# A two-layer transformer with routed experts: the eight shared-expert steps placed ahead of the routed expert blocks

## What was changed

All eight shared steps run ahead of the blocks, on all engines, and SyncE fetches their operand there. The loop behind the blocks holds the combines (VectorE) and the stores (SyncE) alone. The work, its shapes and the buffers are the same.

```diff
@@ SyncE
             fetch(0)
+            with sp.Fori(1, NS) as step:
+                fetch_shared(step)
             sp.wait_ge(maxed, 16 * NS)
...
             load_block(2, 0)
-            fetch_shared(FRONT)
...
                 store_block(j, j % 2)
-            fetch_shared(FRONT + 1)
...
-            with sp.Fori(0, (NS - FRONT - 1) // 2 - 1) as i:
-                for u in range(2):
-                    fetch_shared(FRONT + 2 * i + u + 2)
-                    store(2 * i + u, u)
-            fetch_shared(NS - 1)
-            with sp.Fori((NS - FRONT - 1) // 2 - 1, NS // 2) as i:
+            with sp.Fori(0, NS // 2) as i:
                 for u in range(2):
                     store(2 * i + u, u)
@@ VectorE
-            shared(0)
+            with dve.Fori(0, NS) as s:
+                shared(s)
...
-            dve.wait_ge(y_used, FRONT)
-            shared(FRONT)
+            dve.wait_ge(y_used, NS)
             for s in range(2):
-                shared(FRONT + 1 + s)
                 combine(s, 0, s)
-            with dve.Fori(1, (NS - FRONT - 1) // 2) as i:
-                for u in range(2):
-                    shared(FRONT + 1 + 2 * i + u)
-                    combine(2 * i + u, i, u)
-            with dve.Fori((NS - FRONT - 1) // 2, NS // 2) as i:
+            with dve.Fori(1, NS // 2) as i:
                 for u in range(2):
                     combine(2 * i + u, i, u)
@@ ScalarE
             shared(0)
+            with act.Fori(1, NS) as s:
+                shared(s)
...
-            with act.Fori(FRONT, NS) as s:
-                shared(s)
@@ TensorE
             shared(0)
-            pe.wait_ge(y_used, FRONT)
-            pe.wait_ge(bias_added, FRONT)
+            with pe.Fori(1, NS) as s:
+                shared(s)
+            pe.wait_ge(y_used, NS)
+            pe.wait_ge(bias_added, NS)
...
-            pe.wait_ge(yb_done, BLOCKS)
-            with pe.Fori(FRONT, NS) as s:
-                shared(s)
```

More of the change, by code:

```diff
@@ L50 @@
 EARLY, EARLY1 = 12, 8
-FRONT = 1
 def build(nc, x, wqkv0, wout0, wg0, w_exp0, b_exp0, wqkv1, bqkv1, wout1, bout1, wgate1, bgate1, pos_bias,
```

## The computation

```python
def _L1_ffn_ref(x, gate_w, gate_b, w1, b1, w2, b2, ws1, bs1, ws2, bs2):
    E, K, HID = (8, 2, 512)
    xf = x.reshape(-1, DIM)
    logits = xf @ gate_w + gate_b
    top_w, top_i = jax.lax.top_k(logits, K)
    gw = jax.nn.softmax(top_w, axis=-1).astype(xf.dtype)
    combine = (gw[:, :, None] * jax.nn.one_hot(top_i, E, dtype=xf.dtype)).sum(axis=1)
    out = jnp.zeros_like(xf)
    for e in range(E):
        h = jax.nn.gelu(xf @ w1[e] + b1[e], approximate=False)
        out = out + combine[:, e:e + 1] * (h @ w2[e] + b2[e])
    shared = jax.nn.gelu(xf @ ws1 + bs1, approximate=False) @ ws2 + bs2
    return (out + shared).reshape(orig_shape)
...
xn = _layernorm(x, axis=-1)
x = x + _L1_attn_ref(xn, ...) + _L1_ffn_ref(xn, ...)
```

## The kernel as it stood

| | |
|---|---|
| time, median of three | 1176.01 us |
| lowest, highest | 1164.77, 1181.48 us |
| span of the profiled execution | 1300.2 us |
| granted TensorE clock, mean over the span | 0.851 |
| busy: PE, DVE, ACT, POOL | 943.5, 667.1, 368.1, 330.5 us |
| DMA | 113.41 MB, mean 87 GB/s |

### Its profile

One profiled execution on the slowest core, in us unless ns is written; L12 is line 12 of the kernel. 1 busy time (PEld: TensorE's weight loads), 2 busy tenths in 40 slices (PEclk: granted clock), 3 DMA queues, 4 the chain that ended last, 5 costly groups with the idle time before them and its releaser, 6 DMA issues.

```text
span 1300.2 us, 25545 instructions
## 1 busy us (share of the span) xinstructions
PE 943.5 (73%) x9002; PEld 647.8 (50%) x9002; DVE 667.1 (51%) x2325; ACT 368.1 (28%) x691; POOL 330.5 (25%) x341
## 2 busy tenths in 40 slices
PE   4876778767544888898989888652288999984056
PEld 2444445444342566665656566431156888862034
DVE  5866766674434667777767777730161222210034
ACT  2443434332111323333223323110033333330021
POOL 5311222126722203112121202257500000037700
PEclk9977888787775899999979999875599999996578
DMA  7633333322243112121212123011113666632112
GB/s 222 175 87 94 109 109 109 103 78 75 65 120 95 57 43 75 30 69 32 65 32 65 41 80 64 22 55 53 37 47 90 190 193 192 192 110 60 52 38 65
DMA packets 127358, 113.41 MB, mean 87 GB/s; under 512 B 10781, under 2 KB 110824, under 8 KB 124232
## 3 DMA queue, kind: packets, MB, share of 16 engines
q1 hardware_dynamic: 121032, 99.84, 27.1%
q0 software_dynamic: 6272, 12.86, 3.6%
HBM read 70.63 MB, written 37.83 MB: 83 GB/s over the span
## 4 chain that ended last, share of the span: by engine, by line
PE 29%; issue 29%; DVE 16%; another core or an unknown queue 11%; DMA 6%; SPq 4%; POOL 3%; ACT 1%; DVEq 0%; POOLq 0%; ACTq 0%
PE psN L1388 4%; PE psN L1728 3%; DMA tables<-in_L_ffn_w 3%; PE psS L1554 3%; DVE psS L894 2%; PE psS L1695 2%; PE psN L1704 2%; PE psS L1551 2%; PE psS L1718 1%; PE psS L1540 1%; DVE wide_all L881 1%; DVE psS L892 1%; DVE xn L668 1%; POOL rstd L486 1%
## 5 line engine op out<-in xcount | busy, mean ns | idle before, releaser
L1388 PE MATMUL psN<-wide_all,vpad 128*32 128x256 f32 (+1 forms) x2048 | 134.8, 367 | 31.3 <-issue 30.4
L1388 PE MATMUL psN<-wide_all,ones_pad 128*32 128x256 f32 (+1 forms) x2048 | 133.8, 370 | 9.3 <-issue 9.0
L1176 ACT ACTIVATE wide_all<-psS 128x768 f32<-128x768 f32 x128 | 96.8, 809 | 134.3 <-PE psS L1369 116.6
L881 DVE TENSOR_TENSOR wide_all<-psS,tables 128x384 f32<-128x384 f32 x128 | 68.8, 553 | 120.0 <-PE psS L1540 60.6
L1262 ACT ACTIVATE wide_all<-psS 128x384 f32<-128x384 f32 x128 | 61.1, 490 | 242.5 <-PE psS L1540 173.7
L631 POOL DMA_INDIRECT tables<-y_slots,slots_at x64 | 61.1, 955 | 244.2 <-DMA y_slots<-tables 225.0
L1551 PE MATMUL psS<-qs,ks 96*128 96x128 bf16 (+1 forms) x512 | 108.4, 258 | 18.8 <-DVE smax L894 13.4
L687 DVE SCALAR_TENSOR_TENSOR wide_all<-wide_all,diagcap 128x1024 f32<-128x1024 f32 x64 | 78.5, 1227 | 77.6 <-ACT wide_all L1176 75.1
L894 DVE CUSTOM_DVE_ANT_0 psS<-psS,tables 128x256 f32<-128x256 f32 x256 | 118.3, 462 | 0.0
L892 DVE CUSTOM_DVE_ANT_0 psS<-psS,tables 128x128 f32<-128x128 f32 x256 | 82.0, 320 | 69.9 <-issue 69.7
L1554 PE MATMUL psS<-tables,flip 128*128 128x128 bf16 (+1 forms) x768 | 107.0, 257 | 3.8 <-issue 3.8
(11 more groups left out here) (272 smaller groups left out, 1740.8 us busy)
## 6 DMA issues: line engine op xcount, KB each, us to landing
tables<-in_L_ffn_w SPq DMA_DIRECT2D x80, 256.0 KB, 3.1
scr_q<-q_parts SPq DMA_DIRECT2D x32, 192.0 KB, 2.3
scr_k<-k_parts SPq DMA_DIRECT2D x32, 192.0 KB, 2.3
qs<-scr_q SPq DMA_DIRECT2D x32, 192.0 KB
ks<-scr_k SPq DMA_DIRECT2D x32, 192.0 KB
x_slots<-ones_sq SPq DMA_DIRECT2D x8, 640.0 KB, 6.7
tables<-x_slots SPq DMA_DIRECT2D x40, 128.0 KB, 2.3
y_slots<-tables SPq DMA_DIRECT2D x40, 128.0 KB, 3.0
```

The lines of the kernel that those rows point to most:

```text
L881: dve.tensor_tensor(probs[q][:, 2 * half + 1, :], psS[half][:, 1, 0:QW], btab[:, 8 * half + 4 + q, :], ALU.add).then_inc(biased, 1)
L1176: act.activation(probs[q][:, 2 * half:2 * half + 2, :], psS[half][:, :, 0:QW], ACT.Exp, scale=SCALE).then_inc(exp_done, 1)
L1388: last = pe.matmul(psN[u][VW * g:VW * (g + 1), at + to[0]:at + to[1]], w, probs[q][:, g, cols[0]:cols[1]], start=(q == 0 and part == 0 and ...
```

## Timing with the edit

Run time went up by 3.8%.

The kernel after takes 1222.05 us (median of four runs, 1207.65 to 1222.68) against 1176.83 us of the kernel before (now four runs): slower by 45.2 us, ratio 1.0382 with a 95% interval of 1.0307 to 1.0457, which is 36 to 54 us. Its profiled execution took 1222.68 us with a span of 1220.9 us and a mean granted clock of 0.868. Here the span lies within 2 us of the execution's time.

What follows compares the result with a forecast made beforehand. The prediction took GpSimd's 80 us of gathers to bound the kernel's end, hiding the seven shared steps; moving them costs 58.6 us less 4 us of gains, about +54 us, giving 1230 us, range 1203 to 1242.

Steps and rivals of the forecast that it cites:

- the seven steps hid behind the gathers: Behind the blocks: seven shared steps, 58.6 us of TensorE, fill time that GpSimd's 80 us of gathers need anyway.
- shared steps that ended a little after the gathers: At the kernel's end: if shared steps outlast the gathers, a few us come back, within 4 us for both gains.
- the front steps cover a short wait for scattered tokens: Ahead of the blocks: the moved steps may hide a short wait for scattered tokens, within 4 us for both gains.
- the two stretches without progress belong to that record and not to the timed runs: Stretches of 53.29 and 72.57 us beside indirect DMAs, 126 us together, are added by recording and absent from timed runs.
- the stall is real, and the change costs about +10 us: During the gathers: steps hid nothing, 53 us ran in the open; net +10 to +26 us; within 2% given 0.10.

## Afterwards

### Why the prediction was right, and which term it sized wrong

**The cause of the outcome.** In the kernel before, seven of the eight shared steps ran on TensorE beside GpSimd's 64 gathers, which start only when the last block is stored, take about 80 us and set the end alone. The change takes those steps, 7 times 8.37 = 58.6 us, out of the gathers' shadow. In front they hide 15.7 us of another wait, the one for the scattered tokens, so blocks, gathers and end come 43 us later. With only 8 of the 64 gathers left, the two orders took 1153.38 and 1149.69 us, the same within their intervals, instead of 1176.83 and 1222.05 us. There the first block still came 44 us later in the new order, but from the first gather to the end it took 26.0 us against 67.5 in the old, where with all 64 gathers both took 88: the loss is the lost overlap.

**The sum, from two undisturbed records.** The record that the prediction was read from spans 1300.2 us, with two long stretches in which the engines hardly moved; a second record of the same kernel, which spans 1172.1 us, is free of them and is used here. From the first shared matmul to the first block's first matmul the kernel before took 26.6 us (886.18 to 912.79), the kernel after 69.6 us (891.76 to 961.35): +43.0. From there to the first gather both need the same (171.9 and 171.6 us; 167.5 to 171.9 in seven records), and from the first gather to the last too (79.7 and 79.8 us). The rest of the spans' difference, 48.8 us, is +5.6 us ahead of the first shared step, where the kernels do the same: it began at 879.6 to 891.8 us in seven records, both ends of the range in the new order, and the difference there is not the change's. The timed difference, 45.2 us with an interval of 36 to 54, agrees with 43; by itself it would not tell 43 from 54.

```profile
912.79 0.66 PE L1712 MATMUL psA<-ident,tables 128*128 128x128 f32 x2 [15.03 <-DMA tables<-in_L_ffn_w]
961.35 0.44 PE L1701 MATMUL psA<-ident,tables 128*128 128x128 f32 x2 [0.85 <-DVE X L1049]
```

These are the first block's first matmul in the kernel before (second record) and in the kernel after, by TensorE's timeline (start, us, what, idle time before it and what ended that). Before, TensorE idled 15.03 us and was released by a DMA; after, 0.85 us, released by VectorE. The wait is used up.

**Step: the seven steps hid behind the gathers.** Right. In the second record of the kernel before, the last shared product ends at 1142 us, and the last gather is issued at 1164.4 us. The steps had some 22 us to spare, so the first of the prediction's two terms of gain, shared steps that ended a little after the gathers, was zero.

**Step: the front steps cover a short wait for scattered tokens; 4 us for this and the former together.** The prediction said of the place in front that TensorE has nothing to hide the steps behind, and allowed for this wait as a possibility; it worked the 4 us out from no row. The mechanism was right and the size was off: the wait is 15.03 us of idle TensorE, and the start of the blocks moves by 15.7 us when it goes. It ends when the last of 64 scatters has landed, at 908.4 us, and the loads after it. With half of the scatters left out of the kernel before, it took 1157.23 us, 16.0 us less, and the two orders then differed by 56.8 us, close to seven whole steps. With two more steps moved in front, it took 1173.25 us against 1173.26: they cost nothing. 58.6 - 15.7 = 42.9 us would have been +43 instead of +54; 1222.05 us lies 8 us below the 1230 forecast, inside a range of 1203 to 1242 that left room for a term of 4 us to measure 15.7. The first record, with the stretches in which the engines hardly moved, hid the wait: there the first shared step began at 975.5 us, 44.6 us behind the last scatter (930.9). Taking the stretch of 53.29 us out of it does not give the size back either: the first shared step then begins at 922.2 us and the first block could begin at 933.2 (10.95 us later, as with half the scatters), while the scattered tokens would allow it at 937.5 (6.6 us behind the last scatter, as in the second record): a wait of 4 us. The other 11 us are missing because beside the scatter the engines had lost about 23 us more than that stretch, and the scatter, which waited for their results once, only 11 of these (93.0 us from its first to its last start against 81.6). The chain of waits of the first record has these losses too, as short pieces ahead of the long one:

```profile
845.60 5.84 another core or an unknown queue
...
852.02 9.03 issue
...
875.44 5.55 issue
...
885.19 53.29 another core or an unknown queue
```

**Step: the two stretches without progress belong to that record and not to the timed runs.** Right in its result: a second record of the unchanged kernel spans 1172.1 us at a time of 1173.98 us, six records of the kernel after and of variants are free of it too, and none of 25 timed runs of the kernel before exceeded 1181.48 us. That it was the recording as such, as the prediction held, is not shown, and is doubtful: seven other recordings ran without it. The cause of the stall stays open. The arithmetic, 53 + 73 us as the excess of the span over the median, agreed partly by chance. Set against the second record, the first is longer by 128.1 us: 13.3 ahead of the scatter (its first issue at 837.9 against 824.6), 76.0 from there to the first shared step (137.6 against 61.6), 55.9 from the first gather to the end (143.3 against 87.4), and 17.1 shorter between (181.4 against 198.5), where the stall had used up the wait for the scatter. So beside the scatter the loss is 23 us more than the one stretch of 53, and in the tail 17 us less than 73, where the gathers' pace covered a part.

**The rival: the stall is real, and the change costs about +10 us.** It fell by the second record of the kernel before, in which the steps ran beside the gathers without a stall, and by the time itself, +45.2 us.

### What to carry to other kernels

Work that stands beside a serial stretch of another engine, and ends before it, costs nothing, and a change that moves it must find it another shadow. Look for all idle time of the engine at the new place, and subtract it whole; read its size from a record in which both sides of the wait, the producer's end and the consumer's start, are undisturbed. Here the wait for the scatter can hide 15 us of TensorE work and the gathers 80: of the eight shared steps, three in front of the blocks and five behind took the same time as one and seven, since the gathers set the end either way, and only what is moved beyond those 15 us is paid for. When a profile's span is far above the timed runs, find the stretch that carries the excess, and record a second time before any wait is sized from it: a stall hides waits of other engines, and taking the one long stretch out by hand would have given 4 us here for a wait of 15.

### What was unexpected in the hardware's behaviour

In one record of the kernel before, TensorE, VectorE and ScalarE hardly moved for 53 and 73 us beside GpSimd's indirect DMAs, while GpSimd kept its rate (0.97 and 0.96 us an instruction, 0.30 us between). TensorE was busy for 12 of 54 us and 13 of 73, and its granted clock read 0.50 and 0.55 there, so at the lower of its levels, 1.2 GHz, for all or most of it. The DMA engines were busy 13 to 19% of that time, so they were not loaded. Seven other records, of this kernel, the one after and variants, don't show it, and its cause is not known.

The gathers don't slow the matmuls beside them, nor these the gathers. In the second record of the kernel before, VectorE's additions of the first six shared steps behind the blocks start 8.37 us apart beside the gathers (1091.16 to 1133.01 us), and in the kernel after a step takes 8.37 us with no gather beside it. The 64 gathers took 79.7 us beside TensorE's work and 79.8 us alone.
